# A fused graph, attention and mixture kernel: paired attention heads, masses on GpSimd, one joined norm

### What is the reference?

```python
for l in range(4):                                   # edge layers
    m = relu(x[src] + edge_attr @ We[l] + be[l])
    h = ((1 + eps[l]) * x + segment_sum(m, dst)) @ W1[l] + b1[l]
    h = relu(batch_norm(h, gamma[l], beta[l]))
    x = relu(h @ W2[l] + b2[l])
x = x_in + x
hx = layernorm(layernorm(x)) * ln_g + ln_b
q, k, v = hx @ Wq, hx @ Wk, hx @ Wv                  # 8 heads of 64
q, k = l2norm(q) * 8 * qn_g, l2norm(k) * 8 * kn_g
scores = where(causal, q @ k.T / 8, min)             # 1250 x 1250 for each head
o = softmax(scores) @ v
y = o @ Wo                                           # then 8 gated experts,
                                                     # a neighbour mean, and a small pipeline
```

### Which lines change?

- Last edge layer: each block's rows get bias, relu and residual in two VectorE instructions as soon as its product is there, and go straight into x; their statistics follow. ScalarE no longer takes part, except for the square roots.
- The two norms become one, with the variance term `v * (1 + eps) + eps^2`; the first two chunks are normed inside the edge layer, the third in the next stage. The gain and the bias are applied by ScalarE when it stores the turned rows. The weights for v and q are loaded earlier, into the gather buffers.
- Attention: keys go pairwise, head 0 and head 1 of the same block. The value matmuls of the two heads use 64 columns each, into halves of one bank. GpSimd adds the probabilities up by key block, and two matmuls with 64 columns of ones make the masses of a stage. The peak spread moves from GpSimd to VectorE; there is one division per stage over 128 partitions instead of two over 64. Score banks go from 3 to 2, probability slots from 6 to 8, staged q and k are doubled, and stages of a pair of heads run from the last chunk to the first.
- The clearing of the pair sums moves from the dense part of the first layer into the end of its gather loop.

```diff
+def twice_normed(k, vec, chain, root_ready, root_done, turn, ci, told):
+
+
+    b0, nb = COLS[ci]
+    span = slice(b0, b0 + nb)
+    for b in range(b0, b0 + nb):
+        chain.mark(vec.bn_aggr(k.mv2[:, b, :], k.stats2[:, b, :]))
+    chain.wait()
+    chain.step(vec.tensor_scalar(k.rstd2[:, span], k.mv2[:, span, 1], 1.0 + LN_EPS, LN_EPS * LN_EPS,
+                                 ALU.mult, ALU.add))
+    vec.sem_inc(root_ready, 1)
+    vec.wait_ge(root_done, turn)
+    chain.step(vec.reciprocal(k.rstd2[:, span], k.rstd2[:, span]))
+    for b in range(b0, b0 + nb):
+        vec.tensor_scalar(k.xn[:, b, :], k.x[:, b, :], k.mv2[:, b, 0:1], k.rstd2[:, b:b + 1],
+                          ALU.subtract, ALU.mult).then_inc(told, 1)
...
+        CLEARED = [slice(i, i + 1) for i in range(NB - 2)] + [slice(NB - 2, NB)]
...
+                sp.wait_ge(agg_done, L)
+                for i, name in enumerate(("L0_ffn_Wv", "L0_ffn_Wq")):
+                    sp.dma_start(k.wv_wq[:, i], weights(a[name])).then_inc(k.wv_wq_loaded, 16)
...
+                        if first and g >= LAG and GROUP_AT[g - LAG] >= G0:
+                            vec.memset(sums_of_pairs[:, CLEARED[GROUP_AT[g - LAG] - G0], :], 0).then_inc(sums_cleared, 1)
...
-                            if first and ci < 2:
-                                of = slice((ci * KC + m) * NB // 8, (ci * KC + m + 1) * NB // 8)
-                                vec.memset(sums_of_pairs[:, of, :], 0).then_inc(sums_cleared, 1)
...
-                vec.tensor_tensor(k.x[:], k.x[:], k.xn[:], ALU.add).then_inc(vsteps, 1)
-                vec.wait_ge(vsteps, 3 + L * (NTR + KC + 5))
+                vec.wait_ge(vsteps, 2 + L * (NTR + KC + 5))
+                ln = Chain(vec, ln_steps)
+                for b in range(NB):
+                    vec.wait_ge(mm2, (L - 1) * NB + b + 1)
+                    vec.tensor_tensor(k.xn[:, b, :], mm_ps[b % 4][0:NP, :], b2[0:NP, :], ALU.add).then_inc(added2, 1)
+                    vec.wait_ge(added2, (L - 1) * NB + b + 1)
+                    ln.step(vec.scalar_tensor_tensor(k.x[:, b, :], k.xn[:, b, :], 0.0, k.x[:, b, :], ALU.max, ALU.add))
+                    ln.mark(vec.bn_stats(k.stats2[:, b, :], k.x[:, b, :]))
+                    for ci in range(2):
+                        if b + 1 == COLS[ci + 1][0]:
+                            ln.wait()
+                            twice_normed(k, vec, ln, ln_root, ln_rooted, ci + 1, ci, hx_ready)
+                ln.wait()
+                vec.wait_ge(hx_ready, COLS[2][0])
...
-                for ci, (b0, nb) in enumerate(COLS):
-                    blocks = range(b0, b0 + nb)
-                    norm_rows(vec, ch, root_ready, root_done, k.x, k.xn, stats, mv, rstd, 2 * ci + 1, blocks)
-                    norm_rows(vec, ch, root_ready, root_done, k.xn, hx, stats, mv, rstd, 2 * ci + 2, blocks)
-                    if ci == 0:
-                        vec.wait_ge(ln_loaded, 96)
-
-                        ch.mark(vec.tensor_scalar(gains[:, 0:1], gains[:, 0:1], float(DH) ** 0.5, None, ALU.mult))
-                    for b in blocks:
-                        ch.mark(vec.tensor_tensor(hx[:, b, :], hx[:, b, :], ln_g[0:NP, :], ALU.mult))
-                    ch.wait()
-                    for b in blocks:
-                        vec.tensor_tensor(hx[:, b, :], hx[:, b, :], ln_b[0:NP, :], ALU.add).then_inc(hx_ready, 1)
+                twice_normed(k, vec, ch, root_ready, root_done, 1, 2, hx_ready)
+                vec.wait_ge(gains_loaded, 64)
+                vec.tensor_scalar(gains[:, 0:1], gains[:, 0:1], float(DH) ** 0.5, None, ALU.mult).then_inc(gains_set, 1)
...
-                        act.activation(hxT[:, kc, b0 * NP:(b0 + nb) * NP], tr_ps[kc % 2][:, 0:nb * NP], ACT.Copy
+                        act.activation(hxT[:, kc, b0 * NP:(b0 + nb) * NP], tr_ps[kc % 2][:, 0:nb * NP], ACT.Identity,
+                                       bias=k.ln_cols[:, 1, kc:kc + 1], scale=k.ln_cols[:, 0, kc:kc + 1]
...
-    STAGES = [(pr, ci) for pr in range(PAIRS) for ci in range(NCH)]
+    STAGES = [(pr, ci) for pr in range(PAIRS) for ci in reversed(range(NCH))]
     NS = len(STAGES)
-    SLOTS, LAG = 6, 2
+    SLOTS, LAG = 8, 2
...
-        return [(hh, t) for hh in range(2) for t in range(b0 + nb)]
+        return [(hh, t) for t in range(b0 + nb) for hh in range(2)]
...
-        s_ps = [k.psum(f"s_ps{i}", [P, BANK], F32, c) for i in range(3)]
+        s_ps = [k.psum(f"s_ps{i}", [P, BANK], F32, c) for i in range(2)]
...
+        mass_ps = k.psum("mass_ps", [P, BANK], F32, c)
...
-                def spread_peaks(s, hh):
-                    b0, nb = COLS[STAGES[s][1]]
-                    gp.wait_ge(peaked, 2 * s + hh + 1)
-                    if s:
-                        gp.wait_ge(peak_turned, 2 * (s - 1) + hh + 1)
-                    gp.tensor_tensor(spread[:, hh, 0:nb, :],
-                                     k.ident[0:NP, 0:NP].unsqueeze(1).broadcast_to([NP, nb, NP]),
-                                     peak[:, hh, b0:b0 + nb].unsqueeze(2).broadcast_to([NP, nb, NP]),
-                                     ALU.mult).then_inc(spread_set, 1)
-
-                for hh in range(2):
-                    spread_peaks(0, hh)
+                aux.step(gp.memset(ka[AUX[0]:AUX[0] + 1, :, 0, :], 1.0))
+                aux.step(gp.memset(qa[0:DH, :, 1, :], 0.0))
+                aux.step(gp.memset(ka[0:DH, :, 1, :], 0.0))
+                aux.step(gp.memset(ka[AUX[1]:AUX[1] + 1, :, 1, :], 1.0))
+
+                def add_mass(s, x):
+                    hh, t = KU[s][x]
+                    n = K0[s] + x
+                    first, w = span_of(s, hh, t)
+                    at = (first - COLS[STAGES[s][1]][0]) * NP
+                    into = mass[:, s % 2, hh, at:at + w]
+                    if t == 0:
+                        if s >= 2 and hh == 0:
+                            gp.wait_ge(massed, s - 1)
+                        gp.tensor_copy(into, probT[:, n % SLOTS, 0:w]).then_inc(added, 1)
+                    else:
+                        gp.wait_ge(added, n - 1)
+                        gp.tensor_tensor(into, into, probT[:, n % SLOTS, 0:w], ALU.add).then_inc(added, 1)
+
                 for s in range(NS):
                     for x, (hh, t) in enumerate(KU[s]):
+                        n = K0[s] + x
+                        gp.wait_ge(exped, n + 1)
                         if t >= COLS[STAGES[s][1]][0]:
-                            n = K0[s] + x
-
-                            gp.wait_ge(exped, n + 1)
+
                             part = probT[:, n % SLOTS, 0:NP]
                             gp.affine_select(out=part, in_=part, compare_op=ALU.is_ge, fill=0.0, base=0,
                                              pattern=[[1, NP]], channel_multiplier=-1).then_inc(cut, 1)
-                        if s + 1 < NS and x >= len(KU[s]) - 2:
-                            spread_peaks(s + 1, x - len(KU[s]) + 2)
+                            gp.wait_ge(cut, D0[s] + diagonals(s, x + 1))
+                        add_mass(s, x)
...
-                    if t >= b0:
-                        pe.wait_ge(cut, D0[s] + diagonals(s, x + 1))
-                    else:
-                        pe.wait_ge(exped, n + 1)
-                    if t == 0 and s:
-                        pe.wait_ge(out_set, 2 * (s - 1) + hh + 1)
                     at = (first - b0) * NP
-                    pe.matmul(o_ps[hh][:, at:at + w], k.vx[:, pr, t, hh * DH:hh * DH + P],
+                    pe.matmul(o_ps[s % 2][HEAD[hh], at:at + w], k.vx[:, pr, t, 2 * hh * DH:2 * hh * DH + DH],
                               probT[:, n % SLOTS, 0:w], start=(t == 0), stop=(t == b0 + nb - 1)
                               ).then_inc(weighed, 1)
+
+                def value_pair(n):
+                    s, x = KEYS[n]
+                    hh, t = KU[s][x]
+                    if t >= COLS[STAGES[s][1]][0]:
+                        pe.wait_ge(cut, D0[s] + diagonals(s, x + 2))
+                    else:
+                        pe.wait_ge(exped, n + 2)
+                    if t == 0 and s >= 2:
+                        pe.wait_ge(out_set, s - 1)
+                    values(n)
+                    values(n + 1)
+
+                def masses(s):
+                    w = COLS[STAGES[s][1]][1] * NP
+                    pe.wait_ge(added, K0[s + 1])
+                    if s:
+                        pe.wait_ge(out_set, s)
+                    for hh in range(2):
+                        last = pe.matmul(mass_ps[HEAD[hh], 0:w], ones[:], mass[:, s % 2, hh, 0:w], start=True, stop=True)
+                    last.then_inc(massed, 1)
...
-                    for x in range(len(KU[s])):
+                    for x in range(0, len(KU[s]), 2):
                         keys(s, x)
-                        for y in range(quota(s, x), quota(s, x + 1)):
+                        keys(s, x + 1)
+                        for y in range(quota(s, x), quota(s, x + 2)):
                             score(s + 1, y)
```

(135 more changed lines are left out.)

42 lines of the change are left out of this document (15 added, 27 removed).

### What does the profiler show before the change?

The page is one execution under the profiler, slowest core; times in us unless marked ns, Lnnn a source line. Parts: engine busy times, 40 slices in busy tenths (PEclk is TensorE's granted clock), DMA queues, the critical chain, the costliest instruction groups (busy, mean ns, idle before and its releaser), DMA issues. The chain is left out here.

```text
span 3239.6 us, 35006 instructions
## 1 busy us (share of the span) xinstructions
PE 2861.2 (88%) x7927; PEld 1224.0 (38%) x7927; DVE 2066.7 (64%) x3308; ACT 1814.5 (56%) x4821; POOL 1377.9 (43%) x1512
## 2 busy tenths in 40 slices
PE   3998887789998789998889989869999999998998
PEld 1323233233334333333433333434344464444433
DVE  7888874788995489888388899463555514113142
ACT  4666643899994799997489999332222220111001
POOL 5777750677772377775077777100111102001010
PEclk9999998999999899999999999989899888999995
DMA  6777750777772477775177777210100010100000
GB/s 200 210 211 211 210 164 23 225 202 211 205 204 78 161 201 211 205 205 166 37 231 211 204 205 211 86 46 1 29 17 16 16 67 13 39 26 29 6 22 10
DMA packets 150183, 406.98 MB, mean 126 GB/s; under 512 B 37335, under 2 KB 45994, under 8 KB 149679
## 3 DMA queue, kind: packets, MB, share of 16 engines
q0 software_dynamic: 106432, 348.28, 37.3%
q1 hardware_dynamic: 42210, 53.84, 5.3%
q10 hardware_dynamic: 1338, 2.62, 0.2%
HBM read 383.27 MB, written 16.75 MB: 123 GB/s over the span
## 5 line engine op out<-in xcount | busy, mean ns | idle before, releaser
L742 POOL DMA_INDIRECT gathered_rows<-node_table,src_i x1328 | 1257.4, 947 | 736.5 <-DMA node_table<-xe 303.9
L1009 PE MATMUL sum_ps<-gathered_rows,one_hot_dst 128*128 128x512 f32 x2656 | 1299.4, 607 | 94.6 <-DVE gathered_rows L771 35.8
L771 DVE SCALAR_TENSOR_TENSOR gathered_rows<-we_ps,weight_neg,gathered_rows 128x512 f32<-128x512 f32 x1328 | 947.7, 746 | 162.6 <-DMA gathered_rows<-node_table,src_i 101.8
L1009 PEld LDWEIGHTS sum_ps<-gathered_rows,one_hot_dst 128*128 128x128 f32 x2656 | 468.7, 190 | 585.3 <-issue 510.5
L784 DVE TENSOR_TENSOR agg<-sum_ps,agg 125x512 f32 x684 | 468.3, 685 | 76.6 <-PEq L1012 70.6
L917 ACT ACTIVATE hT<-iota_src_odd,pair_src_neg 128x1251 bf16<-128x1251 int16 x360 | 478.4, 1329 | 67.9 <-PE mm_ps L1118 67.6
L932 ACT ACTIVATE dst_distance<-iota_dst,dst_neg 128x128 f32<-128x128 f32 x1328 | 512.7, 386 | 0.0
L941 ACT ACTIVATE one_hot_dst<-dst_distance 128x128 f32<-128x128 f32 x1328 | 394.4, 297 | 141.1 <-PE sum_ps L1009 135.4
L1118 PE MATMUL mm_ps<-hT 128*128 128x417 bf16 x1080 | 251.3, 341 | 84.0 <-DVE sums_of_pairs L796 27.9
L1118 PEld LDWEIGHTS mm_ps<-hT 128*128 128x128 bf16 x1080 | 80.9, 97 | 403.7 <-issue 182.0
L1556 ACT ACTIVATE probT<-t_ps 125x250 f32<-125x250 f32 (+3 forms) x176 | 76.0, 432 | 184.6 <-PE t_ps L1497 184.4
(11 more groups left out here) (326 smaller groups left out, 2450.4 us busy)
## 6 DMA issues: line engine op xcount, KB each, us to landing
gathered_rows<-node_table,src_i POOLq DMA_INDIRECT x1328, 3.7
node_table<-xe SPq DMA_DIRECT2D x40, 256.0 KB, 2.0
gine_w<-in_L_gnn_W SPq DMA_DIRECT2D x8, 1024.0 KB, 13.8
moe_w<-in_L_ffn_W SPq DMA_DIRECT2D x16, 512.0 KB, 4.8
pair_sums<-sums_of_pairs SPq DMA_DIRECT2D x1, 3127.5 KB, 8.8
pair_sums_in<-pair_sums SPq DMA_DIRECT2D x1, 3127.5 KB, 11.4
q_and_peak<-qT SPq DMA_DIRECT2D x8, 312.5 KB, 3.3
k_and_one<-kT SPq DMA_DIRECT2D x8, 312.5 KB, 4.4
```

The costliest lines, as they stand in the source:

```text
L742: gp.indirect_dma_start(out=rowsb[:, s, :], out_offset=None, in_=k.node_table[:, :], in_offset=bass.IndirectOffsetOnAxis(ap=k.src_i[:, COL ...
L771: vec.scalar_tensor_tensor(rowsb[:, s, :], we_ps[:], k.weight_neg[:, COLUMN[t]:COLUMN[t] + 1], rowsb[:, s, :], ALU.mult, ALU.max).then_inc ...
L1009: pe.matmul(sum_ps[g % BANKS][:], hot[:, s, :], rowsb[:, s, :], start=(t == FIRST[g]), stop=(t + 1 == END[g])).then_inc(slot_free, 1)
```

### How fast was the old version?

| what | value |
|---|---|
| median of 3 runs | 3240.15 us |
| the profiled execution, its own time | 3241.73 us |
| its span in the profile | 3239.6 us |
| TensorE (matmul) busy | 2861.2 us, 88% |
| VectorE busy | 2066.7 us, 64% |
| ScalarE busy | 1814.5 us, 56% |
| GpSimd busy | 1377.9 us, 43% |

### What happened to the run time?

Run time stayed within half a per cent, up by 0.35%.

The changed kernel takes 3252.39 us (median of 6 runs, 3248.42 to 3256.80), the kernel before 3242.15 us in the same runs (3236.02 to 3243.35). The ratio is 1.0035, with a 95% interval of 1.0022 to 1.0048: it is slower by 10 us. The profiled execution took 3252.27 us.

The account below looks back on a forecast made before the run. TensorE was taken to bound both changed stretches, norms and attention. From 3240 us, 23 us for the norms and 22 us net for attention came off and 8 us of losses were added: 3203 us, between 3168 and 3234 us.

Parts of the forecast that it names:

- The net gains that I forecast: Norms and attention together: 23 us from the norms and 22 us net from attention come off the 3240 us.
- the term for losses: Attention: waits behind GpSimd's additions and cuts, and for VectorE's reductions with two score banks, cost 8 us together.
- The forecast for the slow side: Attention: no overlap on columns, masses 22 us on top, waits reach 20 us, giving 3259 us; slower had chance 0.09.
- The overlap of heads on columns: Attention: two heads' value matmuls overlap as scores do; the two widest forms' 106 us shrink a third, 36 us.
- The masses: Attention: matmuls for the masses, 12 stages of four records, cost 22 us in series and 14 us overlapped.
- GpSimd's 176 additions: Attention: additions take GpSimd some 124 us plus 23.6 us of cuts, under half the stretch; narrow diagonal blocks will wait.
- The norms and the rest: Between edge layers and turned rows: idle 25.5 us falls to about 4, giving about 21 us plus 2 by clock.
- The 2 us more: After the norms: TensorE's clock should fall less after a shorter pause, which gives 2 us.
- The clearing of the pair sums: First layer: clearing them earlier was counted as nothing.
- My net gain of 22 us: Attention: 36 us saved on value matmuls less 14 us for overlapped mass matmuls, before losses.
- the value term: Attention: the two widest value forms, 106 us, shrink by about a third, 36 us.

### Why was the prediction wrong?

I forecast 3203 us and the kernel takes 3252 us, against 3242 us before. The net gains that I forecast, 45 us, are near what the traces show: attention begins 28.5 us earlier, and with a third score bank TensorE is busy in it for 23.8 us less. In part that was luck. What failed is the term for losses, which I put at 8 us; counted from these gains the losses are some 62 us by my estimate (3252 - 3242 + 28.5 + 23.8).

- **The main cause.** In attention TensorE waits before it computes scores, because both score banks still hold scores that VectorE has not reduced; VectorE is behind a 3.28 us reciprocal or still at the previous pair of reductions. With a third score bank, and the masses in the bank of the peak rows, the changed kernel took 3200.9 us instead of 3252.4 us; with two banks and the reciprocals cut to 4 columns, so that the other quotients are left out, it took 3210.3 us. Most of the loss came through the clock: in the profiled executions the third bank made attention 44.6 us shorter, of which 9.6 us were idle time and 35 us the same matmuls at a granted clock of 0.92 instead of 0.80. In the trace of the changed kernel a pause of 2.73 us is followed by stretches at the lower level (1.2 GHz), where two 250-wide products take 2.03 us; two of the same shape took 1.11 us just before the pause. The Trainium skill, "TensorE: Matmul & The Clock Gate", section "A second HAM failure mode: psum-queue depth-cycling", describes short idle times between groups of matmuls that cycle through PSUM banks, with a clock that swings between its two levels; this case's trace shows such a swing, 1.11 us and 2.03 us for two products of the same shape within 8 us.
- **How firm the link from pauses to clock is.** That the banks and VectorE's long instruction cost the time is shown by the two repairs. That it goes by pauses that lower the clock is read from their order in the trace, and the length of the pauses is not all of it. With the chunks of queries walked from first to last, TensorE's idle time was 40.0 us instead of 41.6 us, yet the clock was 0.87 and the kernel took 3231.4 us. The attention of before fell to the lower level too, from 2536 to 2548 us, with no single pause above 0.75 us in the 25 us ahead. A further wait, for the peaks that VectorE and no longer GpSimd spreads, grew from 5.3 to 10.0 us; no run moved that work back.
- **The losses step.** I put the wait for two score banks and for GpSimd at 8 us in all. Idle time alone grew by 24 us (17.8 to 41.6), and I gave the clock no term in attention at all, although the trace of before shows a clock of 0.93 there and so had something to lose; it fell to 0.80, and attention grew from 325.0 to 360.0 us. The forecast for the slow side, 20 us of waits, was also too small and rested on another step, matmuls that do not overlap.
- **Two banks alone do not explain it.** The old attention with two score banks instead of three lost only 11 us (3253.4 against 3242.5 us). The new one has shorter value work between the scores, sends two or more score pairs one after the other, and walks the chunks from last to first. Walked from first to last it took 3231.4 us, 21 us less. The crowding of the shortest stage, of 4 key pairs, does not explain it: walked from last to first it carries 12 score matmuls, 8 of them 500 wide, the other way 16, 10 of them 500 wide. What the trace shows is that the longest wait for a score bank went from 2.7 to 1.3 us, while the wait for the spread peaks rose from 10.0 to 19.0 us; why the order matters stays open. That shorter value work is what uncovers the waits is my reading; no run separated it.
- **The overlap of heads on columns.** I took a third off the two widest value forms, 36 us. The value matmuls of all four widths together fell from 129.6 us (54.7 + 51.4 + 13.2 + 10.3) to 76.1 us (33.4 + 27.9 + 8.8 + 6.0), and to 68.7 us with the third bank; a 500-wide pair costs 4 x 25.4 / 96 = 1.06 us instead of 2.14 us, half. The Trainium skill, "TensorEngine Tiling (Array Packing)", section "When to Use Tiling", gives a factor of two for a stationary side of at most 64 columns; the trace agrees. I had taken my third from the score matmuls, a mean of 1.38 us for a pair of 500 columns. At the upper clock such a pair took 1.11 us and one 500-wide value matmul 1.00 us, 2.00 us for a pair, so their overlap too was near a half; the mean of 1.38 us held pairs at the lower clock, of 2.03 us. The rows, two from before and one from the kernel with three score banks, all at a granted clock of 1.00:

```profile
2319.00 1.11 PE L1472 MATMUL s_ps<-kT,qT 64*125 64x500 f32 x4
2321.84 1.00 PE L1513 MATMUL o_ps<-probT,v_ones_v 125*128 125x500 f32 x2
...
2311.25 1.06 PE L1545 MATMUL o_ps<-probT,v_ones_v 125*64 125x500 f32 x4
```

- **The masses.** I set 14 us for their matmuls; they took 11.0 + 2.4 = 13.4 us. Right. The matmuls that turn the peaks, now also side by side, fell from 22.2 to 13.5 us, which I had not counted. GpSimd's 176 additions I set at 124 us; they are 152 additions, 123.8 us, and 24 copies, 12.7 us, so 136.5 us. But that this engine is less than half busy did not make them free: with additions of 4 columns, the rest of each sum left out, the kernel took 3229.9 us, 23 us less, though TensorE's idle time fell by just 3 us. That part came by the clock.
- **The norms and the rest.** I set 23 us. The pause fell from 25.5 to 3.9 us, as I had estimated. The 2 us more that I took for a clock that falls less after a shorter pause did not come: from the first turned row to the first scores TensorE needed 129.3 us before and 129.8 us after. The clearing of the pair sums, which I counted as nothing, gave 8 us. It had stood between VectorE's statistics of the first layer; TensorE's pause ahead of the second product was 15.5 us and is 4.8 us, and that product begins at 525.1 instead of 533.5 us. With the attention of before put back, the kernel took 3206.2 us against 3242.5 us, 36 us less. Its trace is of the fastest of four executions and ends 40 us earlier than that of before: attention begins 30.6 us earlier, the same attention code is 6.8 us shorter at a higher clock (318.2 us at 0.96 against 325.0 us at 0.93), and what follows is 2.4 us shorter.
- **What the attention part is worth without its pauses.** The value matmuls' saving of 61 us (129.6 to 68.7 us) is not TensorE's. The times of different groups overlap where one matmul follows another, and such edges are fewer now: in the trace of before a 250-wide value matmul lasts 0.59 us, and the next product begins 0.43 us after its start. In the trace of before the four attention groups (scores, products with the peaks, values, turned peaks) add up to 365 us, in a stretch in which TensorE was busy for 307.2 us; with three banks they and the masses add up to 320 us, with 283.4 us busy. So at nearly the same clock, 0.93 and 0.92, the change takes 23.8 us from TensorE's busy time. My net gain of 22 us was close to that, by luck: the value term was too small, and this loss of overlap was missing. Even so, with three banks the kernel took 3200.9 us and with the old attention 3206.2 us, and the runs of the two overlap: idle time in attention is 32.0 us against 18.4 us, and the clock was 0.92 against 0.96 in the profiled executions.

Left open: whether the 64-column form also lowers the clock by itself. The clocks of 0.92 with three banks and 0.96 with the old attention come from the slowest and from the fastest execution of these two kernels. Over the whole kernel the granted clock was 0.959 to 0.966 in the four runs with three banks and 0.964 to 0.966 in the four with the old attention, which leaves little room for such an effect; no run separates it from the idle time.

### What carries over to other kernels?

When matmuls in a tuned, interleaved stage get shorter, look first at what they were hiding: the waits of TensorE for a bank, and the longest instruction of the engine that frees it. Price a pause on TensorE not by its length alone: with the third bank 9.6 us less of pauses went with 35 us less of busy time, while in the old attention 8.2 us more of pauses, from one score bank less, went with 2.7 us more. No fixed price comes out of these runs, so leave room for both in a forecast. The saving of a group of matmuls is read from the engine's busy time in the stretch, not from the group alone. A bank given to a new accumulator is taken from a queue, so try the accumulator in a bank that stands empty part of the time before shortening the queue.

### What was not expected of the hardware?

- With the reciprocals cut, 31 us less work on VectorE, an engine that was busy 155 of 360 us, made the kernel 42 us faster.
- The granted clock is not the same from one run to the next. Four executions of the kernel with three banks took 3193.6 to 3209.1 us, at 0.966 down to 0.959 over the whole kernel, and the kernel before with two score banks spread from 3247.0 to 3265.3 us. The old attention took 325.0 us at 0.93 in one program and 318.2 us at 0.96 in another.
- Two heads of 64 columns each ran fully side by side in float32: at the upper clock 1.06 us for a pair of 500-wide matmuls, against 1.00 us for a single one of 128 columns.
